# Scores only from a row's own four tokens on, and a softmax by column blocks of the symmetric scores

## The diff under test

Tokens inside a block of 128 are numbered anew: place 4r+q holds token 32q+r, so that the four rows that PE contracts in one step are neighbours in the scores' columns. A step then works only on the columns from 4r on (block 5: from the first row of its slot on). The square on the diagonal of a block is then half filled. It is scaled by `half` (0.5 inside a row's own four, else 1) and its transpose is added. The columns return to their natural order as they leave the banks. The softmax takes columns instead of rows: for a block of 128 columns, PE spreads minus the row maxima over the partitions (`ones` times a diagonal), DVE adds them to the seven column tiles of S into ET, ACT takes the exponential of ET, and ET goes to the product as it stands, with a 129th column of ones in the tokens for the sum. Scaling and residual are one instruction. The spectral layer's input and residual are put in order by the ACT copies.

```diff
+def pieces(blk, k):
+    wd = width(blk)[0]
+    out = []; o = 0
+    for r in step_rows(blk, k):
+        first = 4 * r if blk < 5 else 4 * PER_STEP[blk] * k
+        out.append((r, first, wd - first, o)); o += 4 * (wd - first)
+    return out
...
-AT_OLD = {2: dict(fill=0, rowmax=1, exp=2, scale=3, pt=4, out=8), ...
-AT_NEW = {0: dict(fill=38, rowmax=41, exp=42, scale=43, pt=44, out=48), 1: ...
+AT_OLD = {2: dict(fill=0, rowmax=2, m=3, sub=4, exp=5, out=7), ...
+AT_NEW = {0: dict(fill=38, rowmax=41, m=42, sub=43, exp=44, out=46), 1: ...
...
 # TensorE
-            def turn_probs(name, blk, b, ts):
+            def spread_max(name, blk, b, d):
+                W(pe, mx, blk + 1, d)
                 bank(name, b)
-                transposes(lambda t: S[:, blk, 128 * t:128 * t + 128], ..., s_fmade, ts)
+                pe.matmul(psF[:, 0:R], ones[0:R, :], diag[0:R, 0:R], start=True, stop=True).then_inc(s_fmade, 1)
...
-                    ins = pe.matmul(psF[0:R, 0:128], PT[:, t, 0:R], nrm[:, t, :], ...)
+                    ins = pe.matmul(psF[0:R, 0:129], ET[0:TOK_ROWS[t], t, 0:R], nrm[0:TOK_ROWS[t], t, :], ...)
...
-                        for n, r in enumerate(rows):
-                            for h in range(nch):
+                        for r, first, wr, o in pieces(blk, k):
+                            for lo, hi in ((4 * r, w), (w, wd))[0:nch]:
                                 for q in range(4):
-                                    ins = pe.matmul(psS[32 * q:32 * q + 32, buf, h, 0:w], vhot[:, 31 - r:63 - r], ring[:, st % RINGS, g0 + h * w:g0 + h * w + w],
+                                    c = o + q * wr - first
+                                    ins = pe.matmul(flatS[32 * q:32 * q + 32, at + lo:at + hi], vhot[:, 31 - r:63 - r], ring[:, st % RINGS, c + lo:c + hi],
...
 # ScalarE
-                act.activation(S[0:R, blk, 0:T], S[0:R, blk, 0:T], ACT.Exp, bias=small[0:R, blk:blk + 1], accum_out=...)
+                act.activation(ET[:, :, 0:R], ET[:, :, 0:R], ACT.Exp).then_inc(ex.s, 1)
...
-                        n = 4 * len(step_rows(blk, k)) * width(blk)[0]
+                        n = filled_at(blk, k)
                         act.activation(ring[:, st % RINGS, 0:n], ring[:, st % RINGS, 0:n], ACT.Tanh).then_inc(th.s, 1)
...
 # VectorE
-                dve.tensor_copy(S[0:R, blk, 128 * blk:T]..., psS[0:R, buffer_of(blk), 0:nch, o:o + w]).then_inc(Sev.s, 1)
+                    dve.tensor_tensor(natural(S[:, blk, c0:c1]), flatS[:, o:o + 128]..., half[:, :]..., ALU.mult).then_inc(Sev.s, 1)
+                    if blk < 5: dve.tensor_copy(natural3(S[:, blk, c1:BLOCKED]), flatS[...]).then_inc(Sev.s, 1)
+                    dve.tensor_copy(S[:, blk, BLOCKED:T], flatS[...]).then_inc(Sev.s, 1)
...
+                if lo == blk:
+                    c.do(dve.tensor_tensor(S[:, blk, cols], S[:, blk, cols], psF[:, 0:128], ALU.add))
...
-            def scale(blk, d):
-                c.link(dve.reciprocal(...)); dve.tensor_scalar(S[0:R, blk, 0:T], S[0:R, blk, 0:T], ...)
-            def turned(name, blk, b, lo, hi):
-                dve.tensor_copy(PT[:, lo:hi, 0:R], psF[:, 0:128 * (hi - lo)]...).then_inc(s_fread, 1)
+            def max_diagonal(blk):
+                dve.tensor_scalar(diag[0:R, 0:R], ident[0:R, 0:R], small[0:R, blk:blk + 1], None, ALU.mult).then_inc(mx.s, 1)
+            def less_max(name, blk, b):
+                dve.tensor_tensor(ET[:, :, 0:R], S[:, :, 128 * blk:128 * blk + R], psF[:, 0:R].unsqueeze(1).to_broadcast([128, NT, R]), ALU.add).then_inc(s_fread, 1)
...
-                                    dve.tensor_scalar(ring[:, st % RINGS, g * wd:(g + 1) * wd], proj[:, 128 * blk:T], proj[:, i:i + 1], None, ALU.add)
+                                    dve.tensor_scalar(ring[:, st % RINGS, o + q * w:o + (q + 1) * w], proj[:, 128 * blk + first:T], proj[:, i:i + 1], None, ALU.add)
```

More of the change, by code:

```diff
@@ L21 @@
 COST = dict(vec=0.95, act=1.55, merge=1.85)
+BLOCKED = T // 128 * 128
+natural = lambda a: a.rearrange("p (q r) -> p r q", q=4)
+natural3 = lambda a: a.rearrange("p (t q r) -> p t r q", q=4, r=32)
 def distance_steps():
@@ L391, in result @@
                 k.do(dve.tensor_scalar(tmp[:, c, :], tmp[:, c, :], ROUND, ROUND, ALU.add, ALU.subtract))
-                yield AT_OUT[c] + 4
-                k.sync()
-                dve.tensor_scalar(tmp[:, c, :], tmp[:, c, :], 1.0 / LEVELS, None, ALU.mult).then_inc(s_o, 1)
+                if h == 1:
+                    yield AT_OUT[c] + 4
+                    k.sync()
+                    if im == 0: wait(dve, s_st, 16 * d)
+                    both = tmp[:, c - 1:c + 1, :].rearrange("c h t -> c (h t)")
+                    dve.tensor_scalar(natural3(x1o[:, im, 0:BLOCKED]), both[:, 0:BLOCKED].rearrange("p (t r q) -> p t r q", r=32, q=4), 1.0 / LEVELS, None, ALU.mult).then_inc(s_o, 1)
+                    dve.tensor_scalar(x1o[:, im, BLOCKED:T], both[:, BLOCKED:T], 1.0 / LEVELS, None, ALU.mult).then_inc(s_o, 1)
             def tail(d): return [quant(d, c) for c in range(4)] + [result(d, c) for c in range(4)]
@@ L469, in buffer_of, with first_position, filled_at @@
     return 0 if width(blk)[1] == 2 else 1
+def first_position(blk):
+    wd, n, w = width(blk)
+    return 512 - w if n == 2 else 0
+def pieces(blk, k):
[5 more added lines that the diff above has]
+    return out
+def filled_at(blk, k):
+    r, first, w, o = pieces(blk, k)[-1]
+    return o + 4 * w
 def step_rows(blk, k):
@@ L479 @@
 assert len(SLOTS) == NS and NS % RINGS == 0
-SLOT = max(4 * PER_STEP[blk] * width(blk)[0] for blk in ORDER[:6])
+SLOT = max(filled_at(*slot) for slot in SLOTS)
 SUMS = []
@@ L538, in token_layers @@
         small = sb("small", [128, 64]); pad = sb("pad", [128, 8]); corner = sb("corner", [128, TAIL * TAIL])
-        S = sb("S", [128, NT, TP]); ring = sb("ring", [128, RINGS, SLOT]); PT = sb("PT", [128, NT, 128])
+        S = sb("S", [128, NT, TP]); ring = sb("ring", [128, RINGS, SLOT]); ET = sb("ET", [128, NT, 128]); ones = sb("ones", [128, 128]); diag = sb("diag", [128, 128])
         ATw = sum(T - 128 * i for i in range(NT)); ATp = ATw + TP - T
@@ L605, in use, with scored @@
             return len(USES) * b + j - (OLD_USES - NEXT_USES)
+        def scored(pos):
+            return sum(3 if blk < 5 else 2 if blk == 5 else 1 for blk in ORDER[:pos + 1])
+        assert scored(6) == Sev.k
         def in_step(slot, due, tracks):
@@ L715, in root @@
                 pool.tensor_tensor(rstd[:, :], var[:, :], half7[:, :], ALU.pow).then_inc(done.s, 1)
-            pool.wait_ge(s_pc, 14)
+            pool.wait_ge(s_pc, 16)
+            for q in range(4):
+                pool.memset(S[:, q, 0:128], 1.0).then_inc(s_pc, 1)
+            pool.wait_ge(s_pc, 20)
+            for q in range(4):
+                pool.affine_select(out=S[:, q, 0:128].rearrange("p (q r) -> p q r", q=4), in_=S[:, q, 0:128].rearrange("p (q r) -> p q r", q=4), compare_op=ALU.is_ge, fill=0.0, base=127 * q, pattern=[[1, 4], [4, 32]], channel_multiplier=-4).then_inc(s_pc, 1)
             def one_pass(b, p, bb=None):
@@ L750, in next_image @@
                     bank(f"t{h}", b)
-                    transposes(lambda t: nrm[:, t, :], lambda t: psF[:, 128 * (t - 4 * h):128 * (t - 4 * h) + 128], s_fmade, parts[h])
-                for h in range(2):
+                    transposes(lambda t: nrm[:, t, 0:128], lambda t: psF[:, 128 * (t - 4 * h):128 * (t - 4 * h) + 128], s_fmade, parts[h])
+                for h, (lo, hi) in enumerate(WIDE):
                     yield AT_NEXT["w"] + 2 * h
                     bank(f"w{h}", b)
-                    pe.matmul(psF[:, 0:HALF], wa[:, :], proj[:, HALF * h:HALF * (h + 1)], start=True, stop=True).then_inc(s_fmade, 1)
+                    pe.matmul(psF[:, 0:hi - lo], wa[:, :], proj[:, lo:hi], start=True, stop=True).then_inc(s_fmade, 1)
             def fill(name, blk, b, ts):
@@ L759, in fill, with attend @@
                 transposes(lambda t: S[:, blk, 128 * t:128 * t + 128], lambda t: psF[:, 128 * (t - ts[0]):128 * (t - ts[0]) + 128], s_fmade, ts)
-            def turn_probs(name, blk, b, ts):
+            def spread_max(name, blk, b, d):
+                R = TOK_ROWS[blk]
+                W(pe, mx, blk + 1, d)
                 bank(name, b)
-                transposes(lambda t: S[:, blk, 128 * t:128 * t + 128], lambda t: psF[:, 128 * (t - ts[0]):128 * (t - ts[0]) + 128], s_fmade, ts)
-            def attend(name, blk, b, nrm):
+                pe.matmul(psF[:, 0:R], ones[0:R, :], diag[0:R, 0:R], start=True, stop=True).then_inc(s_fmade, 1)
+            def attend(name, blk, b, d, nrm):
                 R = TOK_ROWS[blk]
+                W(pe, ex, blk + 1, d)
                 bank(name, b)
                 for t in tiles:
-                    ins = pe.matmul(psF[0:R, 0:128], PT[:, t, 0:R], nrm[:, t, :], start=(t == 0), stop=(t == 6))
+                    ins = pe.matmul(psF[0:R, 0:129], ET[0:TOK_ROWS[t], t, 0:R], nrm[0:TOK_ROWS[t], t, :], start=(t == 0), stop=(t == 6))
```

(107 more changed lines are left out.)

80 lines of the change are left out of this document (44 added, 36 removed).

## What the kernel has to compute

```python
def _L2_attn_ref(B, W, v):               # B: tokens after a layer norm, 16 x 784 x 128
    Wi = jnp.einsum('bnd,ed->bne', B, W)
    scores = jnp.einsum('d,bijd->bij', v, jnp.tanh(Wi[:, None, :, :] + Wi[:, :, None, :]))
    attn = jax.nn.softmax(scores, axis=-1)
    return jnp.einsum('bij,bjd->bid', attn, B)
...
t = _to_tokens(x)
t = t + _L2_attn_ref(_ln_t(t), L2_attn_W, L2_attn_v)
```

## Baseline

| what | value |
|---|---|
| median of 3 runs | 12988.34 us (12986.25 to 12990.94) |
| the profiled execution: its own time, its span | 12987.82 us, 12986.1 us |
| mean granted clock of PE | 0.988 |
| PE busy | 12249.8 us, 94% |
| DVE busy | 11824.9 us, 91% |
| ACT busy | 11549.4 us, 89% |
| first load of an image in the second part | 6166.6 us after the start |
| DMA | mean 27 GB/s |

### Its profile

One profiled execution on the slowest core, in us unless ns is written; L12 is line 12 of the kernel. 1 busy time (PEld: TensorE's weight loads), 2 busy tenths in 40 slices (PEclk: granted clock), 3 DMA queues, 4 the chain that ended last, 5 costly groups with the idle time before them and its releaser, 6 DMA issues.

```text
span 12986.1 us, 298748 instructions
## 1 busy us (share of the span) xinstructions
PE 12249.8 (94%) x123504; PEld 5869.9 (45%) x123504; DVE 11824.9 (91%) x21373; ACT 11549.4 (89%) x7508; POOL 134.4 (1%) x93
## 2 busy tenths in 40 slices
PE   8999999999999999999578999999999999999999
PEld 3333333333333333333134555555555555555556
DVE  9999999999999999998998898888988889888881
ACT  8999999999999999998888888889888888888872
POOL 0000000000000000000000000000000000000000
PEclk9999999999999999999889999999999999999999
DMA  0000000000000000000101111111111111111113
GB/s 14 2 6 2 4 4 2 7 2 7 2 4 4 2 7 2 4 2 7 50 9 31 50 48 47 45 48 50 49 46 45 49 49 50 46 46 49 48 52 105
DMA packets 290051, 355.22 MB, mean 27 GB/s; under 512 B 28040, under 2 KB 242960, under 8 KB 288656
## 3 DMA queue, kind: packets, MB, share of 16 engines
q1 hardware_dynamic: 288656, 335.48, 8.8%
HBM read 314.14 MB, written 21.23 MB: 26 GB/s over the span
## 4 chain that ended last, share of the span: by engine, by line
PE 30%; DVE 15%; issue 4%; ACT 2%; DVEq 0%; ACTq 0%; POOLq 0%; POOL 0%
PE t_psS L939 11%; DVE t_ring L1330 10%; PE t_psC L896 9%; PE t_psS L907 4%; DVE t_ring L1334 2%; PE t_psF L767 1%; ACT t_ring L1028 1%; PE t_psB L824 1%; PE t_psF L736 1%; PE t_psB L855 1%; DVE t_side L1182 1%; DVE t_tok_after L1246 1%; DVE t_stats L1172 0%; PE t_psB L736 0%; PE t_psS L882 0%
## 5 line engine op out<-in xcount | busy, mean ns | idle before, releaser
L269 ACT ACTIVATE c_ring<-c_xn,c_w_neg 128x1568 f32<-128x1568 f32 x3824 | 5790.6, 1605 | 279.2 <-PE c_acc L228 272.9
L228 PE MATMUL c_acc<-c_ring,c_onehot 128*32 128x392 f32 x68608 | 5763.3, 493 | 136.3 <-DVE c_ring L424 79.2
L1028 ACT ACTIVATE t_ring<-t_ring 128x3136 f32<-128x3136 f32 (+4 forms) x2160 | 5138.6, 2403 | 549.6 <-DVE t_ring L1330 532.7
L1330 DVE TENSOR_SCALAR t_ring<-t_proj 128x784 f32<-128x784 f32 (+4 forms) x10240 | 4275.7, 488 | 560.4 <-PE t_psS L939 546.9
L416 DVE TENSOR_SCALAR c_ring<-c_xn,c_w 128x1568 f32<-128x1568 f32 x4752 | 4570.6, 1033 | 93.4 <-PE c_acc L228 93.3
L228 PEld LDWEIGHTS c_acc<-c_ring,c_onehot 128*32 128x32 f32 x68608 | 2217.9, 110 | 3655.6 <-issue 3203.7
L939 PE MATMUL t_psS<-t_ring,t_vhot 128*32 128x392 f32 (+3 forms) x36864 | 2839.4, 437 | 184.1 <-ACT t_ring L1028 157.2
L896 PE MATMUL t_psC<-t_filter_work 128*128 128x392 f32 (+3 forms) x6144 | 1644.7, 402 | 47.3 <-ACT t_filter_work L1015 47.2
L939 PEld LDWEIGHTS t_psS<-t_ring,t_vhot 128*32 128x32 f32 x36864 | 1027.6, 111 | 1245.3 <-issue 554.3
L896 PEld LDWEIGHTS t_psC<-t_filter_work 128*128 128x128 f32 x6144 | 1133.8, 192 | 711.8 <-ACT t_filter_work L1015 65.4
L424 DVE SCALAR_TENSOR_TENSOR c_ring<-c_xn,c_w,c_ring 128x784 f32<-128x784 f32 x1280 | 1265.8, 1031 | 97.7 <-ACT c_ring L269 96.3
(11 more groups left out here) (210 smaller groups left out, 3277.8 us busy)
## 6 DMA issues: line engine op xcount, KB each, us to landing
t_filter_work<-in_toep_dram SPq DMA_DIRECT2D x256, 393.0 KB, 3.4
t_filter_work<-mix_scratch SPq DMA_DIRECT2D x512, 192.0 KB, 2.4
t_filter_work<-in_toep_dram SPq DMA_DIRECT2D x256, 197.0 KB, 2.6
t_filter_work<-mix_scratch SPq DMA_DIRECT2D x512, 64.0 KB, 1.8
mix_scratch<-t_filter_work SPq DMA_DIRECT2D x4, 2048.0 KB, 9.5
c_xin<-in_x_dram SPq DMA_DIRECT2D x8, 784.0 KB, 4.3
x_scratch<-c_tmp SPq DMA_DIRECT2D x8, 784.0 KB, 3.5
t_proj<-x_scratch SPq DMA_DIRECT2D x16, 392.0 KB, 3.3
```

The source lines that it names most:

```text
L228: mm = pe.matmul(acc[32 * g:32 * g + 32, ch, 0:HALF], onehot[:, 31 - r:63 - r], ring[:, s % RING, g, ch * HALF:(ch + 1) * HALF], start=(s ...
L269: ins = act.activation(tile4(ring[:, s % RING, g, :]), window(xn, tap), ACT.Relu, bias=w0_neg[:, tap, 4 * r + g:4 * r + g + 1])
L1028: act.activation(ring[:, st % RINGS, 0:n], ring[:, st % RINGS, 0:n], ACT.Tanh).then_inc(th.s, 1)
L1330: dve.tensor_scalar(ring[:, st % RINGS, g * wd:(g + 1) * wd], proj[:, 128 * blk:T], proj[:, i:i + 1], None, ALU.add).then_inc(sums.s, 1)
```

## Timing with the edit

New time over old: 0.9694, so faster.

The changed kernel takes 12590.67 us (median of 4, 12589.17 to 12596.78) against 12987.81 us before: a ratio of 0.9694, 95% interval 0.9682 to 0.9707. It is 397 us faster. The profiled execution's span is 12587.8 us, the mean granted clock 0.987.

A forecast was written before the change was run, and what follows sets the result against it. The prediction took PE as tightest, with DVE and ACT tied to it through the ring. Losses of 29 us on PE, 28 on DVE and about 36 on ACT counted as 25 a pass, sixteen times 400 us: 12,590 us, 12,480 to 12,740.

The forecast's parts named there:

- The columns and their price: Sixteen passes: 39,680 score columns a pass fewer, some 40% of block 5; DVE 0.535, ACT at most 0.88, PE twice 0.25 ns each.
- PE is the tightest: In a 400 us pass over the images: PE is busy 96%, DVE 89%, ACT 87%, so PE is tightest.
- A gain counts in full only if all three get it: In the passes: PE, DVE and ACT wait for each other through the ring, so all three must gain.
- Sixteen times 25 us: In the passes over the images: 25 us of pass time saved, sixteen times, 400 us in all.
- The first part of the kernel: Outside the sixteen passes: it stays as it is, like the layers alone at the end.
- late slots of a block grow light: Within each block: the saving is uneven, late slots become light while their spectral work stays; 25 us of pass time counted.
- The softmax: Each pass: 49 of 70 transposes go, about 13 matmuls come, 0.18 us each; PE gains 6 us, DVE about even.
- The way to a slower kernel: DVE's additions: shifted starts push 0.7 ns a column to 1.1, some 90 us a pass, 14,400 us in all; slower 0.05.

## Review

### Why the prediction held, and which of its reasons did not

**The main cause.** The kernel got 397 us faster because the score steps work on some eighth fewer columns, on all three engines that the ring joins, in each of sixteen passes. With all columns put back on the three engines and the new softmax kept, it took 12985.7 us, as before (ratio 0.9999, 0.999 to 1.0009). Of the three engines DVE's shortening weighs most: with DVE's additions alone back on all columns the kernel took 12884.2 us, 293 of the 397 us lost. PE's matmuls alone back cost 154 us (12744.3), ACT's tanh alone back 90 us (12680.3).

**The columns and their price: right.** The prediction took 39,680 columns a pass off five blocks and 40% off block 5, priced from the trace's own slopes: PE 23 us a pass, DVE 28, ACT 38 to 41. The busy times of these groups fell by 22.6, 28.5 and 38.8 us a pass.

**"PE is the tightest": the step that failed.** PE was busy 96% of a stretch and DVE 89%, and the prediction ranked them by that. After the change it even looked confirmed: a pass lost 25.0 us, PE's busy time 25.1, and PE's idle time stayed at 20 us. That agreement proves nothing, as DVE's busy time fell by 27 us as well. With PE alone shortened, the kernel gained 88 us, not 397; with PE's score matmuls alone back on all columns it lost 154 us, though their busy time rose by 307. The Trainium skill, "Perfetto Trace Analysis", section "Identifying the Most-Contended Engine", warns that the busy share of matmuls is not a good measure of how close TensorE is to roofline. Which engine sets the pace is another question; on that, this case shows that a share of 96% did not give the pace to PE alone (88 us of 397).

**"A gain counts in full only if all three get it": right, and stretch by stretch.** Shortening PE alone gave 88 us, shortening DVE and ACT without PE 242; all three together gave 397, which is 67 more than the sum. The pace changes hands inside a pass, which DVE's evictions of the score blocks cut into stretches. ("PE full" is the changed kernel with PE's work alone back on all columns, and so for DVE and ACT.) During block 0 it is PE, with ACT near (the stretch went from 108.0 us to 111.4 with PE full, to 110.0 with ACT full, and stayed at 107.7 with DVE full). In the stretches of blocks 1 and 3, PE full cost 2.1 and 2.0 us and DVE full 2.6 and 2.2, of 4.0 and 3.5 gained in all: each of the two had to fall. In that of block 4, DVE full cost 5.3 us and PE full 1.9. In the stretch of block 2 and most of block 5 it is DVE nearly alone: 75.8 us, 82.7 with DVE full, 75.7 with PE full, 76.6 with ACT full. And in the three opening passes DVE weighs most, then ACT (DVE full cost 65 us of their 81.5, ACT full 38, PE full 14).

**Sixteen times 25 us: right in the sum, not evenly.** The loop's eleven passes gave 25.0 us each, the three opening ones 27.2 each, the last two with the layers after them 47.5 together. The first part of the kernel gave nothing (5.5 us later at the first load). That the total, 12590.67 us, came within 1 us of the forecast of 12,590 is luck. The prediction had PE losing 29 us and took 25 of pass time by a judgement, that late slots of a block grow light while other work in them stays; PE's busy time in fact fell by no more than 25.1, and whether light late slots cost anything was not tested.

**The softmax: mis-sized.** The prediction gave it 6 us of PE a pass: 49 of 70 transposes gone and about 13 matmuls added, at 0.18 us each. The kernel has six more transposes, for the half-filled squares, and seven spreads of the maxima, which make 13. Over the loop's eleven passes the score tiles' transposes fell from 139.5 to 57.4 us, the spreading of the maxima took 36.5, and the product with the tokens grew from 139.3 to 153.3: 2.9 us a pass. The transposes came out as priced (7.5 us a pass for 43). The spreads took 3.3 us a pass where seven at 0.18 us make 1.3, and the product's growth, 1.3, was not in the sum. On DVE the prediction took the softmax as paid back; its whole busy time fell by 26.8 us a pass and its additions' by 28.5, so that the rest cost 1.7. On ACT it took the exponentials to cost a few us more; over the loop they took 64.8 us instead of 71.9. Putting the old softmax back cost 26 us in all (12617.2 us; the intervals of the ratios overlap slightly). With all columns in place the new softmax gained nothing that could be measured, though PE's busy time was 57 us lower.

**The way to a slower kernel did not come about.** It was that additions beginning at column 4r would lose their rate. The changed kernel's groups by shape show 562 ns of busy time for each addition of 784 columns and 521 for each of 708: a slope of 0.54 ns a column, as before the change (0.535), while the two-operand form needs 1.09 (3152 ns for 2880). The Trainium skill, "VectorE: DVE Perf Modes", section "What auto-detection actually checks", gives the double rate with a single source when source and destination are in SBUF and their outermost dimensions are both even or equal. The widths here are multiples of four, the same in source and destination, whatever the start, and the trace agrees: the rate stayed at 0.54 ns a column.

**What stays open.** Whether ACT matters in block 0 by its own length or by pushing PE's filter work behind it was not separated. And with DVE's additions alone on all columns, PE ran part of the time at a lower clock (next but one section), so some of the 293 us may be the clock's: PE's busy time was 126 us above the changed kernel's for the same matmuls (11983.2 against 11857.0), which is an estimate of what it cost if all of that delayed the passes. In the stretch of block 1 the clock was 1.00 in both kernels, and DVE full cost 2.6 us there, so the clock is not all of it; in that of block 4 it was 0.93 against 1.00, and its 5.3 us are not separated. No run holds the clock and lengthens DVE alone.

### What to carry to other kernels

In a pipeline of engines joined by a short ring, the busiest engine over a long stretch need not set the pace: give each engine's work back alone, and cut the time at the stages' marks. Here a saving that landed on all three was worth 25.0 us a pass, where their busy times fell by 25, 27 and 39; the same saving on PE alone, 96% busy, was worth 22% of the gain. A matching fall of busy time and of pass time is no proof of cause when several engines fell by nearly the same amount.

### What the runs showed of the hardware

The granted clock of PE was lower where DVE's additions were on all columns and PE's matmuls short. With DVE's additions alone back on all columns the mean granted clock was 0.974, with DVE's and ACT's work back 0.975, against 0.987 in the changed kernel; with all three back it was 0.986. With DVE's alone back the same score matmuls took 2514.5 us of busy time instead of 2478.5. In an 11.1 us stretch at the end of a pass of that kernel, where PE was busy for 7.85 us and DVE for all of it, the clock was 0.56 in the mean, between its two levels of 1.2 and 2.4 GHz; ahead of it PE had been busy 75.27 of 82.7 us at a clock of 0.98. Before the change the same stretch had 1.00, with PE busy for 8.32 of 10.9 us, and ahead of it 79.07 of 83.9 us, also at 0.98.

A matmul of fp32 operands left two records and cost more than twice what a transpose of the same size did: in the changed kernel's loop, 154 records of the spreads took 36.5 us, two for each of 77, and 297 transposes, one record each, 57.4 us. That is 0.47 us a spread and 0.19 us a transpose.
